# A perceiver block on one core: the order of convolution, second attention and routing changed, and the last two expert blocks combined on chip

**Profile.** The page is one execution under the profiler, slowest core; times in us unless marked ns, Lnnn a source line. Parts: engine busy times, 40 slices in busy tenths (PEclk is TensorE's granted clock), DMA queues, the critical chain, the costliest instruction groups (busy, mean ns, idle before and its releaser), DMA issues.

```text
span 448.7 us, 8270 instructions
## 1 busy us (share of the span) xinstructions
PE 412.6 (92%) x3073; PEld 315.4 (70%) x3082; DVE 328.9 (73%) x606; ACT 212.9 (47%) x368; POOL 66.7 (15%) x80
## 2 busy tenths in 40 slices
PE   1999999999999899999768999999999999999990
PEld 1566466689897799984538756788777777788750
DVE  4749787774089944528766995799989898989637
ACT  4245226132247232233426053697788878877200
POOL 2220000000425310211101700000000000000074
PEclk9999999999999899999988999999999999999995
DMA  7999698999921620029033368999999999994353
GB/s 260 399 350 356 224 415 328 406 408 407 409 75 36 235 86 1 3 93 372 9 118 119 144 231 292 364 350 362 393 383 375 376 362 377 357 372 163 135 144 136
DMA packets 50815, 116.96 MB, mean 261 GB/s; under 512 B 3266, under 2 KB 3282, under 8 KB 50784
## 3 DMA queue, kind: packets, MB, share of 16 engines
q1 hardware_dynamic: 38176, 92.28, 56.1%
q10 hardware_dynamic: 10592, 19.41, 11.3%
q0 software_dynamic: 2016, 4.84, 3.6%
HBM read 93.98 MB, written 21.50 MB: 257 GB/s over the span
## 4 chain that ended last, share of the span: by engine, by line
PE 76%; DVE 11%; DMA 5%; issue 3%; POOL 2%; ACT 2%; SPq 0%; DVEq 0%; ACTq 0%; POOLq 0%
PE banks L1927 5%; PE banks L1929 5%; PE banks L1928 5%; PE banks L1958 4%; PE banks L1969 3%; PE banks L1968 3%; PE banks L1967 3%; DMA w<-in_wlT 3%; PE banks L1561 3%; PE banks L1699 3%; PE banks L1777 3%; PE banks L1700 3%; PE banks L1701 3%; PE banks L1563 3%; PE banks L1529 3%
## 5 line engine op out<-in xcount | busy, mean ns | idle before, releaser
L1327 DVE TENSOR_TENSOR w_lo<-w,w_hi 128x1024 fp32r<-128x1024 f32 x48 | 55.4, 1216 | 0.0
L652 ACT ACTIVATE w_hi<-w 128x1024 fp32r<-128x1024 f32 x48 | 47.4, 1096 | 1.6 <-DMA w<-in_w 1.6
L736 ACT ACTIVATE A<-banks,b_sb 128x128 f32<-128x128 f32 x112 | 30.5, 384 | 26.1 <-PE banks L1940 14.7
L1927 PE MATMUL banks<-w_hi,cT_r 128*128 128x512 f32 x100 | 40.1, 401 | 0.6 <-DVE cT_r L1344 0.6
L1929 PE MATMUL banks<-w_hi,cT_r 128*128 128x512 f32 x100 | 39.0, 390 | 0.0
L1928 PE MATMUL banks<-w_lo,cT_r 128*128 128x512 f32 x100 | 39.0, 390 | 0.0
L1701 PE MATMUL banks<-A2r,w_lo 128*128 128x256 f32 x96 | 28.0, 291 | 0.0
L841 POOL TENSOR_TENSOR A<-A,hrec 128x1024 f32<-128x1024 f32 x8 | 17.0, 2129 | 70.0 <-DVE hrec L1167 70.0
L889 POOL DMA_DIRECT2D b_sb<-in_b1T x12 | 6.5, 543 | 138.6 <-ACT A L736 131.7
L1561 PE MATMUL banks<-w_lo,A2r 128*128 128x512 f32 x52 | 22.6, 434 | 2.2 <-DVE A2r L1025 2.1
L1927 PEld LDWEIGHTS banks<-w_hi,cT_r 128*128 128x128 f32 x100 | 18.8, 188 | 4.4 <-DVE cT_r L1344 0.9
(11 more groups left out here) (342 smaller groups left out, 1082.5 us busy)
## 6 DMA issues: line engine op xcount, KB each, us to landing
w<-in_w SPq DMA_DIRECT2D x24, 2048.0 KB, 10.1
rows_dram<-A ACTq DMA_DIRECT2D x1, 14592.0 KB, 45.9
A<-in_ctxT SPq DMA_DIRECT2D x8, 1024.0 KB, 10.8
A<-in_ctx SPq DMA_DIRECT2D x8, 1024.0 KB, 9.5
w<-in_w SPq DMA_DIRECT2D x5, 1024.0 KB, 5.4
rows_dram<-A ACTq DMA_DIRECT2D x13, 256.0 KB, 7.1
w<-in_wlT SPq DMA_DIRECT2D x3, 1024.0 KB, 15.0
wqkv<-in_wqkvT SPq DMA_DIRECT2D x1, 3072.0 KB, 16.1
```

The costliest lines, as they stand in the source:

```text
L652: nc.scalar.activation(w1_hi[:, u, k * F:(k + 1) * F], w1[:, u, k * F:(k + 1) * F], ACT.Copy).then_inc(hi_ready, 1)
L736: ins = nc.scalar.activation(hT[:, u, f, :], HT[f // 4][:, tile(f % 4)], ACT.Gelu, bias=b1_sb[:, u, f:f + 1])
L1327: nc.vector.tensor_tensor(w1_lo[:, u, part], w1[:, u, part], w1_hi[:, u, part].bitcast(F32), ALU.subtract).then_inc(lo_ready, 1)
L1927: mm(HP[u][c][:, :], xr[:, 0, u, k, :], high[:, at], start=(i == 0), stop=False)
```

**Old kernel.**

| | us |
|---|---|
| median of 3 runs | 448.34 (447.58 to 449.81) |
| the profiled execution | 450.27 |
| its span | 448.7 |
| TensorE busy in the span | 412.6 (92%) |
| VectorE busy | 328.9 (73%) |
| ScalarE busy | 212.9 (47%) |
| GpSimd busy | 66.7 (15%) |
| mean granted clock | 0.978 |

**Task.**

```python
# x: (8, 64, 512), ctx: (8, 512, 512); all in float32
x = x + xattn(layernorm(x), ctx, ...)           # cross attention, then a 2048 -> 512 projection
def attn(x):                                     # on layernorm(x)
    q, k, v = split(x @ Wqkv.T + b)              # 16 heads of 32
    ctx = causal_attn(q, k, v)
    q2 = conv1d(ctx, conv_w, width 3, padding 1) + conv_b    # 512 -> 512 channels
    ctx2 = causal_attn(q2, k, v)                 # the same k and v
    return ctx2 @ out_w.T + out_b
x = x + attn(layernorm(x))
def ffn(x):                                      # on layernorm(x); E = 14 experts, F = 1024, top 2
    probs = softmax(x @ gate_w.T)
    top2_p, top2_i = top_k(probs, 2)
    w = top2_p / max(sum(top2_p), 1e-10)
    out_e = gelu(x @ w1[e] + b1[e]) @ w2[e] + b2[e]
    return clip(x + w0 * out_(i0) + w1 * out_(i1), -100, 100)
x = x + ffn(layernorm(x))
```

**Modification.** The convolution does all high products of a piece first, then the low weights, then the low inputs, and all six low parts of its weights are made by VectorE (two were by GpSimd). The second attention's pieces, the output projection in halves, the gate and the dispatch are issued in another order, with the norm's steps apart from one another on VectorE. The loads of rows and weights for blocks 4 and 5 are issued ahead of the loop by fixed expert numbers, with the loop of loads starting at pair 3. The bias b2 is kept as three fp32r row groups (high, low, high), and its product is done ahead of the last `output`. Both of the last two blocks now stay on chip: two one-hot matrices instead of one, of which the positions and weights (`last_places`) are computed ahead of the loop; the gathers wait for the stores of the pair before the last, and the store of the block before the last is gone. The block bookkeeping (`list_blocks`) moves behind the low parts of block 2. The diff is cut to its core.

```diff
-    load_half(3, 1, w1_in[1])
     sp.wait_ge(scattered, 16 * 2 * NT)
     for u in range(2):
         sp.dma_start(xg[:, u, :], rows_dram[(2 + u) * P:(3 + u) * P, :]).then_inc(xg_in[u], 16)
+    sp.wait_ge(h_psum, 2)
+    load_half(3, 1, w1_in[1])
+    for u in range(2):
+        sp.wait_ge(xT_psum, 3 + u)
+        sp.dma_start(xg[:, u, :], rows_dram[(4 + u) * P:(5 + u) * P, :]).then_inc(xg_in[u], 16)
+        sp.wait_ge(y_psum, 3 + u)
+        sp.dma_start(w2[:, u, :].rearrange("p (k f) -> p k f", k=FT),
+                     t["w2"][2 + u].rearrange("(k p) f -> p k f", p=P)).then_inc(w2_in[u], 16)
+        sp.wait_ge(h_psum, 3 + u)
+        sp.dma_start(w1[:, u, :].rearrange("p (k f) -> p k f", k=KT),
+                     t["w1"][4 + u].rearrange("(k p) f -> p k f", p=P)).then_inc(w1_in[u], 16)
     pairs = pair_count(sp)
     def load_w2(b, u):
         e = expert_of(sp, b)
         sp.dma_start(w2[:, u, :].rearrange("p (k f) -> p k f", k=FT),
...
         sp.wait_ge(y_psum, 2 * last + u + 1)
         load_w2(2 * last + u, u)
     for n in range(NT):
-        if n < NT - 1:
+        if n < NT // 2:
             sp.wait_ge(final_ready, n + 1)
         else:
-            sp.wait_ge(final_last, 1)
+            sp.wait_ge(final_last, n + 1 - NT // 2)
...
     split_ahead(0, range(2, 3))
     take(piece("conv", 0, 2))
     take(piece("conv", 0, 3))
-    exponentials(4)
     split_ahead(0, range(3, KT))
-    take(piece("conv", 1, 0))
-    take(piece("conv", 1, 1))
-    exponentials(5)
-    copy_prT(4)
...
+    take(piece("conv", 1, 2))
+    exponentials(5)
+    copy_prT(4)
+    take(piece("conv", 1, 3))
+    split_ahead(1, range(1))
+    exponentials(6)
+    copy_prT(5)
+    copy_prT(6)
     copy_cT(2, 0)
-    copy_prT(2 * NT - 2)
-    exponentials(2 * NT - 1)
+    exponentials(7)
     root(1)
+    copy_prT(7)
     copy_cT(2, 1)
-    copy_prT(2 * NT - 1)
+    split_ahead(1, range(1, 2))
     root(2)
     copy_cT(2, 2)
+    root(3)
+    copy_cT(2, 3)
     act.wait_ge(o_psum, 4 * NT)
     split_ahead(1, range(2, KT))
-    root(3)
-    copy_cT(2, 3)
     for n in range(NT):
         exp_logits(n)
...
-    store_y(2 * last, 0)
     act.wait_ge(y_free[1], 16 * last + 16)
     for c in range(2):
         act.wait_ge(half_psum, c + 1)
         nc.scalar.activation(ysb[:, 1, c * D // 2:(c + 1) * D // 2], HALF[c], ACT.Copy).then_inc(half_taken, 1)
+        if c == 0:
+            act.wait_ge(lastT_psum, 2)
+            nc.scalar.activation(last_wT[:, 1], XT[:, :].rearrange("p (t n) -> p t n", t=NT),
+                                 ACT.Copy).then_inc(half_taken, 1)
...
                 .then_inc(b1_in[u], 16)
-    pool.wait_ge(y_free[0], 16 * pairs + 16)
+    pool.wait_ge(y_free[0], 16 * pairs)
     pool.sem_inc(gather_turn, 1)
...
             pool.indirect_dma_start(got[:, n, c, :], None, rows_dram,
                                     bass.IndirectOffsetOnAxis(ap=slot_i[:, c, n:n + 1], axis=0)) \
                 .then_inc(y_gathered[n][c], 16)
-    for n in range(NT - 1):
+    for n in range(NT // 2):
...
         dve.wait_ge(out_taken, n + 1)
-        norm(n, by_scalar=n > 0)
...
+    def choose(n):
         dve.wait_ge(lg_taken, n + 1)
         link(nc.vector.max(top[:, n, :], lgc[:, n, :]))
-        nc.vector.tensor_scalar(lneg[:, n:n + 1], top[:, n, 0:1], -1.0, None, ALU.mult).then_inc(top_ready, 1)
         link(nc.vector.max_index(topi[:, n, :], top[:, n, :], lgc[:, n, :]))
         link(nc.vector.tensor_copy(topf[:, n, :], topi[:, n, 0:2]))
-        for c in range(2):
-            link(nc.vector.tensor_scalar(oh[:, c, n, :], every, topf[:, n, c:c + 1], None, ALU.is_equal))
+        link(nc.vector.tensor_tensor(oh[:, :, n, :], every.unsqueeze(1).to_broadcast([P, 2, E]),
+                                     topf[:, n, :].unsqueeze(2).to_broadcast([P, 2, E]), ALU.is_equal))
         nc.vector.tensor_tensor(sel[:, n, :], oh[:, 0, n, :], oh[:, 1, n, :], ALU.add).then_inc(sel_ready, 1)
+    def after_choice(n):
+        nc.vector.tensor_scalar(lneg[:, n:n + 1], top[:, n, 0:1], -1.0, None, ALU.mult).then_inc(top_ready, 1)
         if n + 1 < NT:
             dve.wait_ge(sel_ready, n + 1)
...
+    def last_places():
+        once = slot_k[:, :, :].unsqueeze(1).to_broadcast([P, 2, 2, NT])
+        shares = wk[:, :, :].rearrange("p t c -> p c t")
+        link(nc.vector.tensor_tensor(rel[:, :, :, :], once,
+                                     base_slot[:, :].unsqueeze(2).unsqueeze(3).to_broadcast([P, 2, 2, NT]),
+                                     ALU.subtract))
+        link(nc.vector.tensor_scalar(inb[:, :, :, :], rel[:, :, :, :], 0.5, None, ALU.is_gt))
+        link(nc.vector.scalar_tensor_tensor(inb[:, :, :, :], rel[:, :, :, :], float(P) + 0.5, inb[:, :, :, :],
+                                            ALU.is_lt, ALU.mult))
+        link(nc.vector.tensor_tensor(rel[:, :, :, :], rel[:, :, :, :], inb[:, :, :, :], ALU.mult))
+        for c in range(2):
+            link(nc.vector.tensor_tensor(ww[:, c], inb[:, c], shares, ALU.mult))
+        link(nc.vector.tensor_tensor(lpos[:, :, :], rel[:, :, 0], rel[:, :, 1], ALU.add))
+        link(nc.vector.tensor_tensor(lw[:, :, :], ww[:, :, 0], ww[:, :, 1], ALU.add))
+        link(nc.vector.tensor_tensor(wgot[:, :, :], shares, ww[:, 0], ALU.subtract))
+        link(nc.vector.tensor_tensor(wgot[:, :, :], wgot[:, :, :], ww[:, 1], ALU.subtract))
     def split_lo(b, u, parts, done=0):
...
     softmax(0)
     sums(0)
-    add_out_bias(0)
+    low_conv(0)
+    low_conv(1)
+    softmax(1)
+    low_conv(2)
+    sums(1)
+    low_conv(3)
+    dve.wait_ge(rows_zeroed, 16)
+    take_out(0)
+    low_conv(4)
+    low_conv(5)
+    softmax(2)
+    sums(2)
+    take_out(1)
+    softmax(3)
+    sums(3)
+    for n in range(NT):
+        add_out_bias(n)
     dve.wait_ge(slot_row_made, 3)
     link(nc.vector.tensor_copy(slot_row[:, :], slot_row_i))
     link(nc.vector.tensor_copy(over_e, over_e_i))
     link(nc.vector.tensor_copy(over_r, over_r_i))
-    softmax(1)
-    low_conv(0)
-    sums(1)
-    add_out_bias(1)
-    low_conv(1)
-    dve.wait_ge(rows_zeroed, 16)
-    take_out(0)
-    low_conv(2)
-    softmax(2)
-    low_conv(3)
-    sums(2)
-    take_out(1)
-    softmax(3)
-    add_out_bias(2)
-    sums(3)
-    add_out_bias(3)
     take_out(2)
     split_lo_ahead(0, range(2))
     take_out(3)
     softmax(4)
     split_lo_ahead(0, range(2, 3))
     sums(4)
-    split_lo_ahead(0, range(3, KT))
     softmax(5)
     sums(5)
     take_out(4)
     softmax(6)
+    split_lo_ahead(0, range(3, KT))
     sums(6)
+    finish(0)
     take_out(5)
-    finish(0)
+    norm(0)
     softmax(7)
+    finish(1)
     take_out(6)
     sums(7)
-    finish(1)
+    take_logits(0)
+    variance(1)
     choose(0)
-    split_lo_ahead(1, range(1))
+    after_choice(0)
+    norm_by_root(1)
+    finish(2)
+    take_counts(0)
+    variance(2)
+    spread(0)
     take_out(7)
-    finish(2)
+    take_logits(1)
     choose(1)
+    norm_by_root(2)
+    after_choice(1)
     finish(3)
-    take_counts(0)
-    spread(0)
+    variance(3)
+    take_counts(1)
+    norm_by_root(3)
     place(0)
-    take_counts(1)
+    take_logits(2)
+    choose(2)
+    after_choice(2)
     spread(1)
-    choose(2)
     take_counts(2)
     spread(2)
+    take_logits(3)
     choose(3)
     take_counts(3)
     spread(3)
+    take_xT(0, 0)
+    after_choice(3)
     place_rest()
-    take_xT(0, 0)
     take_xT(1, 1)
+    split_lo_ahead(1, range(1))
...
+        link(nc.vector.tensor_tensor(wtmp[:, :, :], oh[:, 0], wk[:, :, 0:1].to_broadcast([P, NT, E]), ALU.mult))
+        link(nc.vector.tensor_tensor(wsel[:, :, :], oh[:, 1], wk[:, :, 1:2].to_broadcast([P, NT, E]), ALU.mult))
+        link(nc.vector.memset(wsel3, 0.0))
+        for at in (0, 32, 64):
+            ins = nc.vector.tensor_tensor(wsel3[:, :, at:at + E], wsel[:, :, :], wtmp[:, :, :], ALU.add)
+            if at < 64:
+                link(ins)
+        ins.then_inc(wsel_ready, 1)
...
         dve.wait_ge(y_free[u], 16 * turn)
         nc.vector.tensor_copy(ysb[:, u, :], YP[:, :]).then_inc(y_taken, 1)
+    dve.sem_inc(y_taken, 1)
     take_h(0, 0)
-    list_blocks()
+    split_lo(2, 0, range(2, KT))
+    routing_shares()
     take_h(1, 1)
-    dve.wait_ge(wselT_psum, 1)
-    nc.vector.tensor_copy(wselT[:, :, :], XT[0:E, :].rearrange("e (t n) -> e t n", t=NT)) \
-        .then_inc(y_taken, 1)
-    split_lo(2, 0, range(2, KT))
     split_lo(2, 0, range(2), 2)
     take_xT(2, 0)
+    list_blocks()
     take_y(0, 0, 1)
     find_last()
+    last_places()
     take_h(2, 0)
     split_lo(3, 1, range(KT))
     take_xT(3, 1)
     take_y(1, 1, 1)
+    dve.wait_ge(wselT_psum, 1)
+    turned = XT[0:ROWS3, :].rearrange("e (t n) -> e t n", t=NT)
+    link(nc.vector.tensor_copy(wselT[:, :, :], turned))
+    nc.vector.tensor_tensor(wselT[64:ROWS3, :, :], turned[64:ROWS3], wselT[64:ROWS3, :, :].bitcast(F32),
+                            ALU.subtract).then_inc(wselT_psum, 1)
...
```

(209 more changed lines are left out.)

145 lines of the change are left out of this document (74 added, 71 removed).

**Effect.** The edit saved 3.4% of the run time.

The changed kernel takes 433.56 us (median of 4 runs, 431.55 to 434.22) against 448.45 us for the kernel before (447.58 to 449.81): a ratio of 0.9662, with a 95% interval of 0.963 to 0.9694. That is 14.9 us less, where 8.3 us were forecast; the time lies 0.9 us under the forecast range.

The account below looks back on a forecast made before the run. It took a serial chain without TensorE to set the end, and VectorE's serial routing work to idle TensorE between 205 and 250 us. 448.3 - 4.5 - 4 - 1 + 1 = 439.8 us; predicted 440.0, range 434.5 to 446.0 us.

Parts of the forecast that it names:

- a serial chain of store, gathers and additions set the end: Tail: copy at 422.2, store, eight indirect gathers from 426.9 to about 439, then VectorE's additions until 446.3 us set the end.
- the gathers would start 13 us earlier and leave the chain: Tail: without the store, gathers start after the previous pair's results, some 13 us earlier, and no longer set the end.
- TensorE then sets the end: Tail: with the gathers gone from the chain, TensorE finishes at 439.7 us and closing the last tile takes 1.9 us.
- the tail saves 4.5 us: Tail: TensorE's end at 439.7 us plus closing, against the old chain's 446.3 us, counted as 4.5 us saved.
- The terms of TensorE's work: Tail: four tiles, each a 512-wide product (about 1 us) beside two halves (1 us), so 8 us.
- the allowance of 2.5 us: Tail, before the four tiles: bias products, second set of transposes and wait for the one-hot matrices, together about 2.5 us.
- filling the routing's waits saves 4 us: Between 205 and 250 us: attention pieces or projection halves put into TensorE's waits, norm's steps separated; 4 us saved.
- Half of the idle time: Between 205 and 250 us: about half of TensorE's 9.7 us idle goes, with part of the clock loss.
- the convolution gives 1 us: Convolution: its reordered products may save 1 us.
- the early loads save nothing: Loop: loads issued ahead save nothing, since TensorE waits for no DMA in the loop.
- VectorE's new work costs 1 us: Before block 3: VectorE gets the position arithmetic, costing about 1 us if it shows.

**Why the time fell further than predicted.**

**The main cause.** The change shortened three separate stretches, each by more than the prediction gave it. It lets TensorE start on the high parts while the low ones are still being made, it puts ready work into TensorE's waits in the second attention and the routing, and it takes the last store off the serial chain at the end. Put back one at a time, these cost 3.3 us (products of high and low parts interleaved again: 436.9 us), 6.2 us (the old order of the second attention and routing: 439.8 us) and 7.1 us (the block before the last stored and gathered again: 440.6 us), against 433.6 us for the changed kernel. By the ratios to the kernel before on the same chip it is 3.8, 6.7 and 7.2 us. The prediction had 1, 4 and 4.5 us. The three sum to 16.6 us, a little above the 14.9 us gained from 448.4 us, so they are not quite independent of one another.

**That a serial chain of store, gathers and additions set the end, and that taking the store away would cut it: right.** With the block before the last stored and gathered again, the first gather starts 11.6 us behind the start of the last loop-form output product (404.44 to 416.06 us); without it, 4.6 us (401.95 to 406.59 us).

**That the gathers would start 13 us earlier and leave the chain, and that TensorE then sets the end: wrong.** Against the start of the last loop-form output product they start 7.5 us earlier (4.6 instead of 12.1 us behind it), and stay on the chain of waits. The store they still wait for took 7.39 us to land, beside the last 2 MB weight loads (mean busy share of the DMA engines 0.89 while it was under way), where the dropped one took 2.61 us (share 0.29). The 13 us fit a store that lands in 2.6 us. The page of the kernel before had the price, in its row of thirteen such stores with their median time to landing, and its trace has 7.9 us for the very store that the gathers would now wait for:

```profile
rows_dram<-A ACTq DMA_DIRECT2D x13, 256.0 KB, 7.1
```

The end is set by the gathers and then by VectorE, which closes the four tiles from 420.54 to 427.47 us. The error cost little: TensorE ends at 424.75 us, and closing the last tile takes 1.9 us, so gathers that were out of the way would have saved at most about 0.9 us, by an estimate from these rows.

**That the tail saves 4.5 us: right in kind, too small.** In the traces the tail shrank from 33.9 to 27.9 us, so 6.0 us. The terms of TensorE's work were too large: one 512-wide and two 256-wide products of a tile took 1.72 us, not 2, so 6.9 us for four tiles instead of 8. Of the allowance of 2.5 us for bias products, a second set of transposes and the wait for the one-hot matrices, the bias products took 1.17 us, the second set 0.60 us, and the wait was not seen.

**That filling the routing's waits saves 4 us: the mechanism was right, the size was missed.** From the last output product of the first attention to the last dispatch the kernel before needed 73.5 us, the changed one 64.8 us, so 8.7 us in the traces, and the order put back costs 6.2 us. The waits there (two on the copied probabilities with 2.3 us, 1.3 us on the attention's output, 3.7 us on the counts, 1.1 us on the spread) fell to 2.3 us in all. "Half of the idle time" was a guess where the rows allowed a check: which work of another tile was ready at each wait. And the clock's share was put too low. The windows of the kernel before:

```profile
220.00:225.00 5.00, 3.83 (x90) 3.50 (x90) 4.13 (x14) 1.68 (x3) 0.00 (x0) 0.95 0.02 3
225.00:230.00 5.00, 5.00 (x10) 2.10 (x10) 3.23 (x15) 0.29 (x1) 0.00 (x0) 0.71 0.00 0
```

A mean of 0.71 over 5 us is 2.9 us at half clock, and 0.95 another 0.5 us: 3.4 us at 1.2 instead of 2.4 GHz, which costs 1.7 us: the eight products of a projection took 5.26 us there and 3.67 us elsewhere. A second such stretch followed the 3.7 us wait and a third the 1.6 us wait ahead of the convolution, so about 5.1 us of the profiled execution before were clock alone, and the profiled execution after shows none before its last microseconds. Part of that is luck: with the same new order, the run that stored and gathered the block before the last again shows one such stretch in its profile. That a wait causes it was shown for the second of the three, by adding work: fourteen zero products in the 3.7 us wait of the old kernel kept the clock full and made it 1.6 us faster (446.4 against 448.0 us, ratio 0.9951, interval 0.9918 to 0.9984). The Trainium skill, "TensorE: Matmul & The Clock Gate", section "HAM oscillation — how this bites in real kernels", describes the same thing: an idle array is put back to half clock and its next work starts slow. This trace agrees, with a mean clock of 0.69 behind the wait. The Trainium skill, same page, section "Terms", prices it as the time at the lower clock times the share of the clock withheld, which gives an estimate of 1.7 us here, and the measured 1.6 us agrees.

**That the convolution gives 1 us, and nothing ahead of it: wrong.** By the last output product of the first attention the changed kernel was 5.5 us ahead in the traces, and interleaving the products again costs 3.3 us. Of the 5.5 us, 2.4 came before the first attention's outputs, from the input projection and q k v: they now start on the high parts while VectorE still makes the low ones. That part of the change was left out of the sum, although the waits of TensorE on low parts stood in the profile before (2.1, 0.5, 0.4 and 0.6 us); in the changed kernel a wait of 1.3 us on a high part is left of them. A further 1.6 us was the wait before the first convolution piece, for which the profile names no releaser, and the rest mostly the half clock behind it. With the products interleaved again, but VectorE still making all low weights early, that wait was only 0.4 us, so both steps share it.

**That the early loads save nothing: right.** With the rows and weights of blocks 4 and 5 asked for inside the loop again the kernel took 433.2 us, and TensorE waited for no load of them.

**That VectorE's new work costs 1 us: the size came out by luck, the cause is another.** From the last dispatch to the last loop-form output the changed kernel needs 168.6 us, 1.4 us more than the old one. The changed kernel has a new wait of 2.0 us there, for the rows of block 2, and about 1.4 us of waits on VectorE's converted rows at the start are gone. The new wait comes from TensorE's own order. It now transposes the rows of block 2 in the middle of the first output product, where the old kernel did it behind the whole product. So it asks for them 15.6 us behind the last dispatch instead of 20.0, and the rows, which must be scattered and land before they are read back, are there at 17.6 us. The rows are from the timelines of the changed kernel and of the kernel before:

```profile
250.96 0.65 PE L1591 MATMUL banks<-ident,A 128*128 128x128 f32 x4 [2.03 <-DMA A<-rows_dram]
```

```profile
267.56 0.60 PE L1529 MATMUL banks<-ident,A 128*128 128x128 f32 x4
```

The second half of that product, 3.6 us of work, followed without a wait; done first, it would by an estimate from these rows have covered the 2.0 us. No run tried it.

**Summed up.** In the traces the tail gave 6.0 us, the routing 8.7 us and what lies ahead of it 5.5 us, less 1.4 us for the stretch between, where the prediction had 4.5, 4 and 1 us, less 1 us.

**What to carry to other kernels.**

List the waits of the engine that sets the time over the whole span, and ask of each whether the change puts ready work into it; do not stop at the stage that the change is named for. Price a wait of TensorE with the half-clock stretch that may follow it, when the windows of the profile show one. Read how long a transfer takes from one that runs under the same load, here a store beside weight loads. When work is moved forward on one engine, ask whether its inputs are there by then, here rows that had yet to be scattered and read back.

**What the runs showed of the hardware.**

- The fall of the clock does not follow the length of the wait alone. A wait of 1.62 us ahead of the convolution was followed by a half-clock stretch in two kernels' profiles, one of 0.82 us in the routing and one of 0.99 us in the input projection in one profile each. A wait of 2.03 us in the changed kernel was not.
- It also differs between executions and kernels with the same waits. With the same old order of routing and the same waits there, one kernel's profile shows three half-clock stretches and the other's shows one. With the new order, one kernel's profile shows one and the changed kernel's none.
- The mean clock of an execution does not tell how many such stretches it had. The four executions of the changed kernel span 431.55 to 434.22 us with mean clocks of 0.997 to 0.992, but the mean also counts the end, where TensorE has no work: there it was 0.77 over 4.9 us in the changed kernel's profile and 1.00 in that of the kernel without the early loads. So how much of the spread is the clock's is not shown. The Trainium skill, "TensorE: Matmul & The Clock Gate", section "What's actually happening", calls the number of products that run at the lower clock at a kernel's start "run-variable"; here the number of later half-clock stretches varies too.
- A 256 KB store landed in 2.3 to 2.6 us with the DMA engines 0.3 busy, and in 7.4 to 7.9 us beside 2 MB weight loads (0.85 to 0.89 busy).
